# Four one-hot buffers in a graph kernel's adjacency loop, a shorter expert routing, and another order of its table writes

**Profile.** How to read it: one execution, slowest core, us unless ns; L and a number is a source line. 1 busy time by engine, 2 the same in 40 slices (tenths; PEclk the granted TensorE clock), 3 DMA queues, 4 the chain that set the end, 5 groups by cost and what they waited for, 6 DMA issues and landing times. The chain is left out here.

```text
span 2802.6 us, 36158 instructions
## 1 busy us (share of the span) xinstructions
PE 2582.9 (92%) x13712; PEld 1673.2 (60%) x13712; DVE 1115.7 (40%) x2349; ACT 576.3 (21%) x1082; POOL 447.5 (16%) x390
## 2 busy tenths in 40 slices
PE   5787998999999999998999998999999769999998
PEld 4566764555554444443655558756955358887786
DVE  7788206000046565653423237304732322322232
ACT  1111102211102333333221013202400112222222
POOL 0000000000004666667000000000000012222222
PEclk7888999999999999999999999999999879999999
DMA  2000202111000000101210202000000755225444
GB/s 80 1 1 12 57 1 61 42 58 33 12 0 1 1 1 1 34 1 29 56 34 29 79 22 58 18 0 9 20 1 23 265 196 185 96 90 179 176 178 152
DMA packets 55245, 160.44 MB, mean 57 GB/s; under 512 B 12822, under 2 KB 38929, under 8 KB 52081
## 3 DMA queue, kind: packets, MB, share of 16 engines
q1 hardware_dynamic: 44268, 90.96, 9.2%
q0 software_dynamic: 10864, 67.91, 8.3%
HBM read 124.97 MB, written 37.39 MB: 58 GB/s over the span
## 5 line engine op out<-in xcount | busy, mean ns | idle before, releaser
L603 PE MATMUL job_banks<-F,weights 128*128 128x417 f32 (+1 forms) x1056 | 380.5, 523 | 15.5 <-DMA weights<-in_m_w 5.8
L603 PEld LDWEIGHTS job_banks<-F,weights 128*128 128x128 f32 x1056 | 203.3, 193 | 190.6 <-issue 181.0
L1729 DVE TENSOR_REDUCE R<-job_banks 125x1 f32<-125x417 f32 x360 | 194.3, 586 | 146.2 <-PE job_banks L917 145.5
L787 PE MATMUL job_banks<-hstage 125*128 125x100 bf16 x2160 | 154.7, 234 | 58.2 <-DVE hstage L1593 52.9
L917 PE MATMUL job_banks<-R,F 64*125 64x417 f32 x720 | 168.1, 546 | 23.2 <-DVE R L1762 11.0
L787 PEld LDWEIGHTS job_banks<-hstage 125*128 125x128 bf16 x2160 | 125.9, 113 | 82.5 <-DVE hstage L1593 81.7
L603 PE MATMUL job_banks<-R,F 125*128 125x417 f32 (+1 forms) x444 | 158.6, 512 | 1.8 <-ACT F L1166 1.2
L951 PE MATMUL job_banks<-F,R 64*125 64x417 f32 x720 | 157.6, 514 | 1.8 <-DVE R L1729 1.8
L1130 PEld LDWEIGHTS job_banks<-kstage,R 128*128 128x128 f32 x1344 | 155.0, 195 | 5.0 <-DVE kstage L2024 1.5
L1130 PE MATMUL job_banks<-kstage,R 128*128 128x128 f32 x1344 | 155.2, 278 | 1.1 <-DVE kstage L2024 1.1
L1070 PE MATMUL job_banks<-weights,F 128*125 128x192 f32 x800 | 147.5, 332 | 6.0 <-DMA TC<-in_gat_w 4.8
(11 more groups left out here) (372 smaller groups left out, 3526.6 us busy)
## 6 DMA issues: line engine op xcount, KB each, us to landing
R<-in_down SPq DMA_DIRECT2D x4, 3072.0 KB, 11.0
R<-in_up SPq DMA_DIRECT2D x4, 3072.0 KB, 18.4
F<-in_down SPq DMA_DIRECT2D x4, 3072.0 KB, 11.7
F<-in_up SPq DMA_DIRECT2D x4, 3072.0 KB, 19.3
weights<-in_wqkv SPq DMA_DIRECT2D x12, 384.0 KB, 3.0
R<-in_gat_wt POOLq DMA_DIRECT2D x1, 4608.0 KB, 14.8
X<-in_x SPq DMA_DIRECT2D x1, 3750.0 KB
x_dram<-X POOLq DMA_DIRECT2D x1, 3750.0 KB, 20.2
```

Of the source, the lines that this page charges most:

```text
L603: mm = nc.tensor.matmul(jp[s][0:m, c, 0:n], lhs(s, k), rhs(k, at, n), start=(k == 0), stop=(k == kts - 1))
L787: mm = nc.tensor.matmul(sets[b % 2][:, k, 0:4 * PER], hot_src[s][:, k * TL:k * TL + P], hot_dst[s].rearrange("p q d -> p (q d)"), start=Fa ...
L1729: V.tensor_reduce(peaks[:, t, h, c:c + 1], banks[0:TL, bank + h, 0:CW], AX.X, ALU.max).then_inc(S["turn_used"], 1)
```

**Starting point.**

| what | before |
| --- | --- |
| measured time, median of 3 | 2803.48 us |
| profiled execution: its own time, its span | 2804.4 us, 2802.6 us |
| PE, DVE, ACT, POOL busy | 92%, 40%, 21%, 16% of the span |
| stretch 70 to 140 us (adjacency) | PE 52.87, DVE 54.93, ACT 13.38 us busy, granted clock 0.89 |
| stretch 210 to 280 us (adjacency) | PE 55.63, DVE 57.58, ACT 12.38 us busy, granted clock 0.83 |
| stretch 2200 to 2250 us (routing) | PE 24.21, DVE 17.39 us busy, granted clock 0.73, DMA 216 GB/s |
| routing on DVE | logits copied at 2229.23, members written at 2252.56 to 2252.74 us |
| in_down and in_up into F, 3072 KB each | 11.7 and 19.3 us from issue to landing |
| x_dram<-X, 3750 KB | 20.2 us from issue to landing |
| one slot of the experts, steady | starts at 2488.63 and at 2510.32 us: 21.69 us |

**Reference program.**

```python
src, dst = ...                      # 20000 edges, sorted by dst, 1250 nodes
deg = segment_sum(ew, col) + 1.0    # GCN
norm = dinv[row] * ew * dinv[col]
agg = segment_sum(norm[:, None] * x[row], col)
...
logits = gelu(x @ w1 + b1) @ w2 + b2          # 8 experts
topv, topi = top_k(softmax(logits), 2)
sparse = sum(one_hot(topi) * topv); sparse /= sum(sparse) + 1e-8
z = gelu(einsum('bsh,ehd->bsed', x, down_w) + down_b)
moe = einsum('bseh,bse->bsh', einsum('bsed,edh->bseh', z, up_w), sparse)
out = x_stream + layer_norm(x + moe) * gamma + beta
```

**Modification.** The adjacency loop gets four buffers. A group's first two tiles are worked before the loop, in buffers 0 and 1, and the loop turns over the other pairs in buffers 2 and 3, at least once per group. The normed rows of this stage are staged on ScalarE, not VectorE. The logits are accumulated token-major in PSUM, with the partial products of the first two feature blocks inside the last job. The choices are made on the logits, and the exponential is used only for the gates, later. Ranks, slots and rows come from one scan, one table and integer shift and mask. TensorE loads four loop bounds ahead of the member matmuls, five behind. The stream's store moves to the SyncE queue behind the last router weights; the base's store and the second expert's weights move behind the gates' store and the first gather. ScalarE runs a square root of its own ahead of each slot's square root.

```diff
-PAD = ET + 1
+PAD = ET + 3
+TURN = 4
...
-        "m_w1": (3, 0), "gates": (1, 1)}
+        "m_w1": (3, 0), "gates": (0, 1)}
...
+                sp.dma_start(stream_dram.rearrange("(p t) d -> p t d", t=TT), t0).then_inc(S["stream_saved"], 16)
                 sp.dma_start(sum_dram.rearrange("(p t) d -> p t d", t=TT)[:, :, 0:D], t0).then_inc(S["sum_made"], 16)
+                E.skip("gates")
+                sp.wait_ge(S["route_ready"], 1)
+                sp.wait_ge(S["gates_ready"], 1)
+                sp.dma_start(sum_dram.rearrange("(p t) d -> p t d", t=TT)[:, :, D:D + 2], two_gates).then_inc(S["sum_made"], 16)
+                sp.wait_ge(S["x_gathered"], 16)
                 sp.wait_ge(S["base_ready"], 1)
                 sp.dma_start(base_dram.rearrange("(p t) d -> p t d", t=TT), xt).then_inc(S["base_made"], 16)
-                E.skip("gates")
                 for t in E.JD:
                     t.wait(sp)
                 expert_weights(1, [(w_down[1], A["down"][1]), (w_up[1], A["up"][1])])
-                sp.wait_ge(S["route_ready"], 1)
-                sp.wait_ge(S["gates_ready"], 1)
-                sp.dma_start(sum_dram.rearrange("(p t) d -> p t d", t=TT)[:, :, D:D + 2], two_gates).then_inc(S["sum_made"], 16)
...
+
+
+                def edge_tile(s, count):
+
+                    pe.wait_ge(S[f"tile_hot{s}"], count)
+                    for k in range(TT):
+                        mm = nc.tensor.matmul(sets[b % 2][:, k, 0:4 * PER], hot_src[s][:, k * TL:k * TL + P],
+                                              hot_dst[s].rearrange("p q d -> p (q d)"), start=False, stop=False,
+                                              skip_group_check=True)
+                    mm.then_inc(S[f"hot_used{s}"], 1)
+
+                for s in range(2):
+                    edge_tile(s, b + 1)
                 with pe.Fori(first, end) as turn:
-                    for s in range(2):
-                        pe.wait_ge(S[f"pair_hot{s}"], turn)
-                        for k in range(TT):
-                            mm = nc.tensor.matmul(sets[b % 2][:, k, 0:4 * PER], hot_src[s][:, k * TL:k * TL + P],
-                                                  hot_dst[s].rearrange("p q d -> p (q d)"), start=False, stop=False,
-                                                  skip_group_check=True)
-                        mm.then_inc(S[f"pair_used{s}"], 1)
+                    for s in range(2, TURN):
+                        edge_tile(s, turn)
...
-                jobs(3, KD, f0)
-                job(lambda s, k: wm2[:, k, :], 3, on(f1), m=8, weights=False)
-                E.wait_all_out()
-                unit([(lambda bank, t=t: bank[0:TL, t * 8:t * 8 + 8], ys[0][0:8, tok(t)]) for t in range(TT)])
+                jobs(2, KD, f0)
+                s = E.next_job()
+                b = E.next_unit()
+                E.W[s].add(16)
+                E.W[s].wait(pe)
+                E.JO[s].wait(pe)
+                E.TO[b].wait(pe)
+                logits = up[b][0:TL, 0:8 * TT].rearrange("p (t e) -> p t e", t=TT)
+                nc.tensor.matmul(logits, col("m_b2", rows=8).to_broadcast([8, TL]),
...
+                                 skip_group_check=True)
+
+                def add_logits(tiles, ks):
+                    for t in tiles:
+                        for k in ks:
+                            mm = nc.tensor.matmul(logits[:, t, :], f1[:, k, tok(t)], wm2[:, k, :], start=False, stop=(k == 2),
+                                                  skip_group_check=True)
+                    return mm
+
+                for c, (at, n) in enumerate(CH):
+                    for k in range(KD):
+                        mm = nc.tensor.matmul(jp[s][:, c, 0:n], slot_w(s, k), f0[:, k, bass.ds(at, n)], start=(k == 0),
+                                              stop=(k == KD - 1))
+                    E.JD[s].inc(mm)
+                    if c == 1:
+                        E.JO[1 - s].wait(pe)
+                        add_logits(range(TT), (0, 1))
+                        pe.wait_ge(S[f"job_out{s}"], E.JO[s].value() + 1)
+                        add_logits(range(3), (2,))
+                for c, tiles in ((2, (3, 4, 5)), (3, (6, 7, 8, 9))):
+                    pe.wait_ge(S[f"job_out{s}"], E.JO[s].value() + c)
+                    mm = add_logits(tiles, (2,))
+                E.JO[s].add(3)
+                E.TD[b].inc(mm)
+                E.TO[b].add(1)
...
-                ends = [pe.value_load(first_slot[0:1, e:e + 1], min_val=1 + (e > 0), max_val=SLOTS - (e == 0))
-                        for e in range(EXPERTS + 1)]
+
+                def bounds_from(e, n):
+                    return [pe.value_load(first_slot[0:1, i:i + 1], min_val=1 + (i > 0), max_val=SLOTS - (i == 0))
+                            for i in range(e, e + n)]
+
+                ends = bounds_from(0, 4)
                 pe.wait_ge(S["one_hot"], 1)
                 for i in range(CHOICES * TT):
                     mm = nc.tensor.matmul(up[0][:, 0:SLOTS + 2], hot_row[i // TT][:, i % TT, :], hot_slot[:, i, :],
                                           start=(i == 0), stop=(i == CHOICES * TT - 1))
                 mm.then_inc(S["one_hot"], 1)
+                ends += bounds_from(4, EXPERTS - 3)
...
+                if row_turned_after(b + 1) is not None:
+                    t = row_turned_after(b + 1)
+                    act.wait_ge(S["rows_scaled"], 1)
+                    if t >= 2:
+                        act.wait_ge(S["side_done"], turns_after(ROWS_AFTER[t - 2] + 1))
+                    move(row_stage[0][t % 2], xt[:, t, :], ACT.Identity, bias=rs2[0:TL, t:t + 1],
+                         scale=rs[0:TL, t:t + 1]).then_inc(S["row_normal"], 1)
...
-                take(lambda s, bank, at, n: move(ys[0][0:8, bass.ds(at, n)], bank[0:8, :], ACT.Identity, bias=col("m_b2", rows=8)))
                 E.skip_in_loop(units=1)
                 act.wait_ge(S["lg_ready"], 1)
-                nc.scalar.activation(lg[0:TL, :], lg[0:TL, :], ACT.Exp).then_inc(S["lg_exp"], 1)
+                nc.scalar.activation(pr[0:TL, :], pr[0:TL, :], ACT.Exp).then_inc(S["lg_exp"], 1)
...
+                            nc.scalar.activation(mneg[:, 0:1], ones[:, 0:1], ACT.Sqrt).then_inc(S["table_loaded"], 1)
+                            act.wait_ge(S["table_loaded"], s)
                             act.wait_ge(S["slot_var"], s)
...
-            V.tensor_scalar(pairs[:, 0:1], pairs[:, 0:1], 1.0, None, ALU.max).then_inc(S["pairs_ready"], 1)
+            V.tensor_scalar(pairs[:, 0:1], pairs[:, 0:1], 2.0, -1.0, ALU.max, ALU.add).then_inc(S["pairs_ready"], 1)
...
+
+                def one_hots(s, e, count):
+
+                    e = nc.s_assert_within(e + (s - 2 * BUCKETS * HALF), 0, PAD - 1, skip_runtime_bounds_check_because=
+                                           "a bucket's turns run over its range of tiles, within 0 to PAD")
+                    dve.wait_ge(S[f"hot_used{s}"], count)
+                    V.tensor_scalar(hot_src[s][:, 0:N], iota[0:TL, :], srcf[:, bass.ds(e, 1)], None, ALU.is_equal)
+                    parts4 = w4[:, bass.ds(e, 1), :].rearrange("p o q -> p q o").to_broadcast([TL, 4, PER])
+                    V.scalar_tensor_tensor(hot_dst[s], here, dstf[:, bass.ds(e, 1)], parts4, ALU.is_equal,
+                                           ALU.mult).then_inc(S[f"tile_hot{s}"], 1)
+
+                for s in range(2):
+                    one_hots(s, first * 2 + shift, b + 1)
                 with dve.Fori(first, end) as turn:
-                    for s in range(2):
-                        e = nc.s_assert_within(turn * 2 + shift + (s - 2 * BUCKETS * HALF), 0, ET, skip_runtime_bounds_check_because=
-                                               "a bucket's turns run over its range of tiles, within 0 to ET")
-                        dve.wait_ge(S[f"pair_used{s}"], turn)
-                        V.tensor_scalar(hot_src[s][:, 0:N], iota[0:TL, :], srcf[:, bass.ds(e, 1)], None, ALU.is_equal)
-                        parts4 = w4[:, bass.ds(e, 1), :].rearrange("p o q -> p q o").to_broadcast([TL, 4, PER])
-                        V.scalar_tensor_tensor(hot_dst[s], here, dstf[:, bass.ds(e, 1)], parts4, ALU.is_equal,
-                                               ALU.mult).then_inc(S[f"pair_hot{s}"], 1)
+                    for s in range(2, TURN):
+                        one_hots(s, turn * 2 + shift, turn)
...
-                if row_turned_after(b + 1) is not None:
-                    row_staged(row_turned_after(b + 1))
+                    V.scalar_tensor_tensor(rs2[0:TL, :], mvt[:, :, 0], -1.0, rs[0:TL, :], ALU.mult, ALU.mult).then_inc(
+                        S["rows_scaled"], 1)
...
-                then(V.tensor_copy(pr3, lg3))
-                hot = [lg3, t3]
-                gates = m10[0:TL, 0:CHOICES * TT]
+                V.tensor_tensor(pr3, lg3, wide(top), ALU.subtract).then_inc(S["lg_ready"], 1)
                 for c in range(CHOICES):
```

(121 more changed lines are left out.)

28 lines of the change are left out of this document (10 added, 18 removed).

**Effect.** The edit saved 1.3% of the run time.

The changed kernel takes 2766.9 us (median of 4 runs, 2765.53 to 2771.36) against 2803.3 us for the kernel before beside it: ratio 0.9872, 95% interval 0.9855 to 0.9889, 36.4 us less. The forecast was 2772 us. It came out near for the wrong sizes: the adjacency stage gained over three times its term, and a wait that was put at nothing took 23 us back.

What follows compares the result with a forecast made beforehand. The prediction saw the adjacency stage held by buffers passed between TensorE and VectorE, routing as one chain, later slots bound by TensorE. Savings of 14 (adjacency), 16 (routing) and 1 (tail), second slot 0, made 31 us: 2772 us, range 2758 to 2786.

Steps and rivals of the forecast that it cites:

- Adjacency: Adjacency stage: four buffers and rows staged on ScalarE save 14 us, half of 30 us.
- the wait of 22.9 us: Adjacency stage: VectorE's wait for a buffer to come free, most of which four buffers were to take.
- the gaps at the starts of groups: Adjacency stage: VectorE's waits at group starts, 18.5 us, were to stay.
- halved the sum: Adjacency stage: only half of 30 us counted, since TensorE is 80% busy at a granted clock of 0.83 to 0.89.
- Rows moved to ScalarE: Adjacency stage: ten staged rows of about 0.68 us leave VectorE, 7 us before halving.
- Routing: Routing before the member matmuls: one chain, shortened by 16 us together.
- Router weights and logits: Routing: router weights' wait of 5.8 us goes, about 1.5 us of low clock too; logits save about 2 us net.
- VectorE's chain and the loop bounds: Routing: some 20 fewer small VectorE instructions save 5 us; four loop bounds fit under the one-hots, 2 us.
- Second slot: Second expert slot: the quicker first gather is given back waiting for base and weights; term 0, give or take 4.
- Tail: End of the kernel: a table load of 1.28 us leaves the tail.

**Why the prediction was right in its direction and near in its time, and wrong in two terms.**

The time of 2766.9 us lies in the range of 2758 to 2786 us and the kernel got faster. The main cause is the adjacency stage: with four one-hot buffers VectorE seldom waits for TensorE to free one (4.6 us in all, where it was 29.3), and the stage ended 47.7 us earlier (290.8 to 243.1 us). With two buffers, and all else of the change kept, it ended at 283.5 us, so the buffers carry 40.4 us and the rows moved to ScalarE the rest, and the kernel took 2810.35 us, against 2806.6 us for the kernel before on that chip. That the time came within 0.2% of the 2772 us forecast was luck, as the terms show.

- **Adjacency, forecast 14 us, measured 47.7 us.** The mechanism was right, the term was mis-sized, in three ways. The forecast took the wait of 22.9 us from a window that began at 60 us; over the whole stage it was 29.3 us. It said that the gaps at the starts of groups stay; they fell from 22.3 to 8.5 us, and with two buffers and the first pair outside the loop they are 21.5 us, so they go with the number of buffers; what they consist of isn't shown. And it halved the sum (half of its 30 us is 15, not 14) because TensorE was 80% busy at a granted clock of 0.83 to 0.89; but TensorE had gaps for want of one-hots, and its clock didn't set the pace: from 60 to 240 us it was granted 0.88 with two buffers, and 0.89 with four and the rows on VectorE, where the stage was 33 us shorter. VectorE's idle time before the one-hots of the sources fell by 38.4 us and 6.7 us of rows left it, 45.1 us of the 47.7.
- **Rows moved to ScalarE, forecast 7 us before halving.** Put back on VectorE, they made the stage 7.4 us longer (5.5 us against the slowest trace with the rows on ScalarE). The halving was wrong.
- **Routing, forecast 16 us, measured 15.3 us** (last row staged to member matmuls, -48.2 to -63.5). Router weights and logits gave 7.9 us of the 9.3 forecast: the 46 matmul passes of 23 logit products inside the job took 6.40 us and the granted clock fell to 0.66 in the stretch with them, so the 12 passes behind them took 6.46 us, 0.54 each, where such passes took 0.35 each at full clock. VectorE's chain and the loop bounds gave 7.4 us of the 7 forecast.
- **Second slot, forecast 0, measured 23 us lost.** The member list to the second slot took 40.8 us before and 63.8 us after. The forecast summed the base's store and the weights as if each had all DMA engines: it took 20.2 us for a store that had gone out of the GpSimd queue, took 19.3 us for the weights, and overlooked the stream's and the sum's store ahead of them. In the SyncE queue a store of 125 rows ran at a share of 0.32 and 123 GB/s, at which 3750 KB take 31 us, and the change put three of them there instead of two. The trace of the kernel before showed both: a share of 0.33 at 125 GB/s from 2210 to 2220 us, and 53.7 us from issue to landing for the same up weights (47.5 us after the change), which were then issued 24.8 us ahead of the member list and now 16.2 us behind it. With the stores split into 112 and 13 rows, same queue and order, the wait fell from 30.23 to 6.22 us and the kernel took 2746.5 us, 0.9785 of before. Holding back the third expert's load did nothing (2768.08 us, the wait 30.77 us), and moving the weights ahead of the base only turned the wait into one of 34.73 us for gathered rows (2772.25 us).
- **Second slot, clock.** Not forecast: behind 30 us of standstill the second slot took 24.0 us instead of 21.7, with a granted clock of 0.62 in its first stretch, another 2.3 us.
- **Tail, forecast 1.28 us, measured 0.8 us** (last slot's start to the end, 31.9 to 31.1 us). The table load left the chain, but the result's scatter now waits 2.27 us for the sum's scatter ahead of it.

The sum of the measured terms, 47.7 + 0.5 + 15.3 - 23.0 - 2.3 + 0.8, with 0.1 of rounding, is the 38.9 us between the spans. Two errors of about +34 and -25 us nearly cancelled. What the forecast didn't see at all is that the last block's part is a net loss: the adjacency part alone took 2758.49 us, 0.9837 of before against 0.9872 with the whole change. Nor does the new routing gain anything with the transfers in their old order (2758.89 us, 0.9835): the slots then wait for other transfers behind the stores.

The Trainium skill bears on the store's width: the page "DMA: Bandwidth & Descriptors", section "Why a DMA increments its semaphore by 16 and not by 1", says that a transfer uses the largest number of engines up to 16 that divides the size of the slowest dimension on both sides, with an exception for some direct copies from the GpSimd queue. For 125 rows that gives 5 of 16 engines, by estimate a share of 0.31. With that rule the traces agree: a share of 0.32 with such stores alone, 0.79 to 1.00 when 112 rows went out together, and a contiguous store of 125 rows landing in 20.9 us from the GpSimd queue, as the exception allows.

**What to carry to other kernels.**

When two engines hand small buffers to and fro, add up every gap of the slower one, those labelled "issue" at loop starts too, before discounting them: with twice the buffers they fell together, from 51.8 to 13.4 us. The other engine's busy share and low clock didn't show a limit here. Before moving a store into another queue or another place, read the DMA share while it alone is under way: at 0.32 the stores ran at 123 GB/s, half of what they reached in two parts (246 to 276 GB/s), and every load behind them pays. Before moving a load to a later place, read how long that very load took and when it landed: 53.7 us were hidden here by an early issue. A gain on the path ahead of such a backlog is lost until the backlog is shorter.

**What the runs showed of the hardware that was not expected.**

- A 128-row load behind a 125-row store is held up in its last part only: with the third expert's load held back, the second expert's up weights took 48.0 us from issue to landing, against a median of 18.9 us of such loads. The share was 1.01 from 2210 to 2220 us and 0.32, at 128 GB/s, from 2230 to 2240 us.
- From the GpSimd queue a contiguous store of 3750 KB landed in 20.9 us, another beside weights in 31.6 us, and one with a row pitch of 770 elements in 61.6 us behind another, at a share of 0.28 to 0.33.
- 46 matmul passes with 8 columns moving, TensorE busy without a gap, were followed by 12 passes of 0.54 us each, against 0.35 us at full clock: the stretch shows 0.66 granted.
